# A graph-network kernel on one core: SyncE waits for the first piece of Wd before it issues the second pair's x, the gates' weights and the second adjacency

## The chip, the cores and the metric

One core of a Trainium2 chip runs the whole program. The metric is the device time of one launch in microseconds; a time given for a kernel is the median of its runs. A separate execution is profiled, and its time and its span (from the first to the last instruction that the profile shows) stand beside the median.

## What is computed

The reference takes 64 graphs of 128 nodes with 256 features each (x), and one integer adjacency matrix of 128 x 128 per graph with labels from 0 to 4. Cut to what matters:

```python
weight = mask / (jnp.sum(mask, axis=-1, keepdims=True) + 1e-8)     # one mask for each label 1..4
agg = jnp.einsum('dbmn,bnh->bmdh', weight, hid).reshape(B, N, 4 * H)
out = relu(agg @ Wd.T + bd)
r = sigmoid(out @ Wri.T + bri + hid @ Wrh.T + brh)
z = sigmoid(out @ Wzi.T + bzi + hid @ Wzh.T + bzh)
n = tanh(out @ Wni.T + bni + r * (hid @ Wnh.T + bnh))
out = (1 - z) * n + z * hid
return (out - mean) / sqrt(var + 1e-5) * gamma + beta
```

Here hid is x, and everything is float32.

## The kernel before

The 64 graphs are worked as 32 pairs. The kernel first multiplies x by Wd (the products are called y), then multiplies each label's mask with its part of y (p_bank), divides by the label's count, adds bd, and transposes the result to o. The gates come from x times the hidden-side weights (wx) and o times the input-side weights (wo). Every factor is split into a rounded part (hi) and the rest (lo), and each product is three matmul passes on TensorE (PE). ScalarE (ACT) writes the hi parts, VectorE (DVE) and GpSimd (POOL) the lo parts.

Each engine has its instruction stream written out by hand: a head for the first two pairs, steps 2 to 5 written out, six rounds of a loop of four steps, two more steps, and a tail. Engines meet through counting semaphores only. Step 2 multiplies block by block; steps 2 and 3 also form sums of weight blocks, with which the later steps need seven block products in place of eight.

All loads of the head go out at the start. SyncE's queue (SP, DMA queue q1) issues, in this order: the first pair's x (256 KB), the block of Wd for b=1, c=0 (256 KB, `load_wd(sp, 1, 0)`), the first adjacency (128 KB), the second pair's x (256 KB, line 317), the hidden-side gate weights in two parts (576 KB and 192 KB, lines 330 and 331, both counted on `wx_loaded`), and the second adjacency (128 KB, line 321). Then SyncE waits until VectorE has the lo part of the first x (`xlo0_ready`) and issues the third pair's x (into the first pair's buffer), bd, the input-side gate weights in two parts, three broadcast vectors (the last of them, line 342, goes into `x_rows`), and, after waits for masks, two more adjacencies. ScalarE's queue (DMA queue q10) carries two blocks of Wd: b=0, c=0, which raises `wd_loaded[0]` and is called the first piece here, and b=0, c=1. GpSimd's queue (q0) carries the block b=1, c=1.

What uses them first, in each engine's order: ScalarE rounds the first x (line 794), the four blocks of Wd (line 798) in the order (0,0), (0,1), (1,0), (1,1), evicts y, rounds the second x (line 833), evicts y again, and then rounds the first block of wx (line 806), for which both parts must have landed. VectorE makes two masks of the first adjacency (line 1302) between the lo parts of Wd's blocks (line 1268), later the masks of the second adjacency (line 1237), and then a sum of bias vectors (line 1327) that needs the three broadcast loads. GpSimd subtracts for the second x (line 1906) and then forms block sums of the third pair's x (lines 1885 to 1891). TensorE runs warming matmuls on zeros (line 423) until the first x and the first piece are rounded, and then the products of the first pair (line 499).

Of the kernel before, what the change touches and what calls it, by code (L numbers as in the profile page):

```python
# [38 lines left out]
def gnn_kernel(nc, x, xT, adjT, wdT, wgT, bd, vectors, out):  # L39
# [4 lines left out]
    with ctx:  # L44
# [6 lines left out]
        def sem(name):  # L51
            return ctx.enter_context(nc.semaphore(name))
# [99 lines left out]
        wd_loaded = [sem(f"wd_loaded{t}") for t in range(2 * HC)]  # L152
# [125 lines left out]
        def run_steps(eng, plain_step, step):  # L278

            for i in range(HEAD, FIRST):  # L280
                (plain_step if i < YS else step)(i, lambda n, k=1: n)
            with eng.Fori(0, ROUNDS) as rnd:
                for i in range(FIRST, FIRST + BODY):
                    step(i, lambda n, k=1: rnd * (BODY * k) + n)
            for i in range(LAST, PAIRS):
                step(i, lambda n, k=1: n)

        def has_pair(k):
            return 0 <= k < PAIRS
# [21 lines left out]
        def load_wd(eng, b, c):  # L311
            eng.dma_start(wd_f[:, c, half(b)], wdT[:, c, half(b)]).then_inc(wd_loaded[b * HC + c], 16)

        @block.sync
        def _(sp):
            def load_x(k, index):
                sp.dma_start(x_f[:, k % 2, 0:4, :], xT[index].rearrange("p (b n) -> p b n", b=4))\
                    .then_inc(x_loaded[k % 2], 16)

            def load_adj(k, index):  # L320
                sp.dma_start(adj_in[:, k % 2, :], adjT[index]).then_inc(adj_loaded[k % 2], 16)

            load_x(0, 0)
            load_wd(sp, 1, 0)
            sp.dma_start(adj_in[:, 0, :], adjT[0]).then_inc(adj_loaded[0], 16)
            load_x(1, 1)

            def load_gates(part, dst, signal):
                src = wgT[part].rearrange("p (b f) -> p b f", b=4)
                sp.dma_start(dst[:, 0:PLAIN, :], src[:, 0:PLAIN, :]).then_inc(signal, 16)  # L330
                sp.dma_start(dst[:, B12, :], src[:, PLAIN, :]).then_inc(signal, 16)

            load_gates(0, wx_f, wx_loaded)
            load_adj(1, 1)

            sp.wait_ge(xlo0_ready, 1)
            load_x(2, 2)
            sp.dma_start(bd_rows[:, :], bd.partition_broadcast(128)).then_inc(bd_loaded, 16)
            load_gates(1, wo_f, wo_loaded)
            sp.dma_start(vec_rows[:, :], vectors[0:4 * H].partition_broadcast(128)).then_inc(vec_loaded, 16)  # L340
            sp.dma_start(half_bias[:, :], vectors[4 * H:6 * H].partition_broadcast(128)).then_inc(vec_loaded, 16)
            sp.dma_start(more_vec[:, :], vectors[6 * H:8 * H].partition_broadcast(128)).then_inc(vec_loaded, 16)
            sp.wait_ge(masks_ready, D)
            load_adj(2, 2)
            sp.wait_ge(masks_ready, 2 * D)
            load_adj(3, 3)
            sp.wait_ge(xlo0_ready, 2)
            sp.wait_ge(xslo1_ready, 1)
            load_x(3, 3)

            def load_rows(k, index):
                sp.dma_start(x_rows[:, k % 2, :, :], x[index].rearrange("p (g f) -> p g f", g=2))\
                    .then_inc(rows_loaded[k % 2], 16)

            def step(i, up):
                if has_pair(i + 2):

                    sp.wait_ge(xlo_ready, up(i - 1))
                    load_x(i, up(i + 2))
                    sp.wait_ge(masks_ready, up(D * (i + 1), D))  # L360
                    load_adj(i, up(i + 2))
                k = i - LAG_GATES
                if k == 0:

                    sp.wait_ge(wdt_ready, 3)
                    sp.wait_ge(wdt_sum, 4)
                    load_rows(0, 0)
                if k == 2:

                    sp.wait_ge(wdt_ready, 4)  # L370
                    load_rows(1, 1)
                if k >= 2:
                    sp.wait_ge(from_ready, up(k - 1))
                    load_rows(k, up(k))
                j = i - LAG_NORM
                if has_pair(j):
                    sp.wait_ge(result_ready, up(2 * j + 2, 2))
                    sp.dma_start(out[up(j)].rearrange("p (g f) -> p g f", g=2), normed[:, j % 2, :, :])\
                        .then_inc(stored[j % 2], 16)

            def rows(k):
                sp.wait_ge(from_ready, k - 1)
                sp.dma_start(x_rows[:, k % 2, :, :], x[k].rearrange("p (g f) -> p g f", g=2))\
                    .then_inc(rows_loaded[k % 2], 16)

            def store(j):
                sp.dma_start(out[j].rearrange("p (g f) -> p g f", g=2), normed[:, j % 2, :, :]).then_inc(stored[j % 2], 16)

            def tail():
                rows(PAIRS - 2)  # L390
                sp.wait_ge(result_ready, 2 * (PAIRS - 3))
                store(PAIRS - 4)
                rows(PAIRS - 1)
                sp.wait_ge(late_ready, 1)
                store(PAIRS - 3)
                sp.wait_ge(late_ready, 2)
                store(PAIRS - 2)
                for g in (ODD, EVEN):
                    sp.wait_ge(end_ready[g], 1)
                    sp.dma_start(out[PAIRS - 1][:, g * H:(g + 1) * H], end_out[:, g, :]).then_inc(stored[1], 16)  # L400

            run_steps(sp, step, step)
            tail()
            sp.wait_ge(stored[0], 16 * PAIRS // 2)
            sp.wait_ge(stored[1], 16 * PAIRS // 2 + 16)
# [1737 lines left out]
```

## Time and profile before

| what | value |
|---|---|
| median of 3 runs | 501.38 us (501.15, 501.38, 502.52) |
| profiled execution, its own time | 501.12 us |
| its span | 499.3 us |
| PE busy, matmul | 488.6 us (98%) |
| PE busy, weight load | 445.3 us (89%) |
| DVE, ACT, POOL busy | 426.1 us (85%), 421.5 us (84%), 369.8 us (74%) |
| mean DMA rate over the span | 67 GB/s |
| DMA rate in the first fortieth of the span (12.5 us) | 287 GB/s |

The span is the time from the first instruction to the last one in one profiled execution. The 1.8 us between it and that execution's time lie around it. A chain of waits is followed back from the last instruction: at each step to what released it, or to the instruction before it on its engine.

### The profile page before, as it was taken

The numbers are of one execution on the slowest core, as the hardware profiler recorded it, in microseconds if no ns is written. First come the engines' busy times: TensorE is split into PE (matmuls) and PEld (weight loads), VectorE is DVE, ScalarE is ACT, GpSimd is POOL, SyncE is SP. The second block draws the span as 40 slices with busy tenths as digits, with TensorE's granted clock in tenths as the row PEclk, the third lists the DMA queues.
The fourth block names the chain that finished last, engine by engine and source line by source line (L and its number), as shares of the span: only waits on it lengthen the run. The fifth ranks groups of instructions, "written<-read, shape, count | busy, mean of one in ns | idle before, by whom it ended". The sixth has DMA issues, their size and how long they took to land.

```text
span 499.3 us, 10649 instructions
## 1 busy us (share of the span) xinstructions
PE 488.6 (98%) x2951; PEld 445.3 (89%) x2951; DVE 426.1 (85%) x1077; ACT 421.5 (84%) x819; POOL 369.8 (74%) x369
## 2 busy tenths in 40 slices
PE   8999999999999999999999999999999999999993
PEld 4899898999999999999999999999999999999992
DVE  4999989889888889888888888888988888988877
ACT  5878998888888888888898988888888888887882
POOL 3889878877777877777877777887776787775445
PEclk9999999999999999999999999999999999999997
DMA  8310322222111222111222111222211122110111
GB/s 287 139 39 1 96 75 75 74 75 75 53 37 60 74 74 74 53 53 42 74 74 74 59 46 44 71 74 74 71 44 39 66 74 74 53 42 23 43 44 63
DMA packets 20261, 33.42 MB, mean 67 GB/s; under 512 B 2256, under 2 KB 6992, under 8 KB 20240
## 3 DMA queue, kind: packets, MB, share of 16 engines
q1 hardware_dynamic: 19872, 32.38, 20.1%
q10 hardware_dynamic: 288, 0.52, 0.4%
q8 instruction: 9, 0.15, 0.1%
q0 software_dynamic: 80, 0.26, 0.1%
q14 instruction: 12, 0.10, 0.1%
HBM read 24.77 MB, written 8.39 MB: 66 GB/s over the span
## 4 chain that ended last, share of the span: by engine, by line
PE 88%; POOL 4%; DVE 3%; issue 2%; DMA 1%; ACT 1%; SPq 0%; POOLq 0%; DVEq 0%; ACTq 0%
PE y_bank L413 26%; PE alpha L413 24%; PE gamma L413 12%; PE p_bank L450 12%; PE beta L413 10%; PE t_bank L458 3%; DMA adj_in<-in_adjT 1%; PE t_bank L439 1%; POOL shared L2073 0%; POOL x_lo L2002 0%; PE y_bank L499 0%; PE mix L413 0%; POOL x_f L1887 0%; DVE wx_lo L1252 0%; POOL shared L2018 0%
## 5 line engine op out<-in xcount | busy, mean ns | idle before, releaser
L450 PE MATMUL p_bank<-y_hi,masks 128*128 128x256 f32 x256 | 66.8, 283 | 0.4 <-DVE y_lo L1262 0.2
L450 PE MATMUL p_bank<-y_lo,masks 128*128 128x256 f32 x256 | 66.5, 282 | 0.0
L2002 POOL TENSOR_TENSOR x_lo<-x_f,x_hi 128x1024 fp32r<-128x1024 f32 x27 | 65.0, 2409 | 0.0
L2007 POOL TENSOR_TENSOR y_lo<-shared,y_hi 128x512 fp32r<-128x512 f32 x28 | 36.7, 1310 | 24.0 <-ACT y_hi L1037 24.0
L1991 POOL TENSOR_TENSOR var_eps<-mean_var,ln_eps 128x2 f32<-128x2 f32 x27 | 5.3, 196 | 64.4 <-DVE mean_var L1614 64.4
L450 PEld LDWEIGHTS p_bank<-y_hi,masks 128*128 128x128 f32 x256 | 48.1, 188 | 3.0 <-issue 1.0
L450 PEld LDWEIGHTS p_bank<-y_lo,masks 128*128 128x128 f32 x256 | 48.2, 188 | 1.3
L413 PE MATMUL y_bank<-wd_hi,x_hi 128*128 128x512 f32 x112 | 46.7, 417 | 0.2 <-DVE shared L1555 0.2
L990 ACT ACTIVATE p_bank<-p_bank,ratio 128x256 f32<-128x256 f32 x112 | 45.3, 448 | 0.3 <-PE p_bank L450 0.3
L413 PE MATMUL y_bank<-wd_lo,x_hi 128*128 128x512 f32 x112 | 44.3, 396 | 0.0
L413 PE MATMUL y_bank<-wd_hi,x_lo 128*128 128x512 f32 x112 | 44.1, 394 | 0.0
L413 PE MATMUL alpha<-wx_hi,x_lo 128*128 128x384 f32 x122 | 41.3, 338 | 0.0
L413 PE MATMUL alpha<-wo_hi,o_lo 128*128 128x384 f32 x122 | 41.2, 338 | 0.0
L413 PE MATMUL alpha<-wo_hi,o_hi 128*128 128x384 f32 x122 | 41.2, 338 | 0.0
L413 PE MATMUL alpha<-wx_hi,x_hi 128*128 128x384 f32 x122 | 41.1, 337 | 0.0
L413 PE MATMUL alpha<-wx_lo,x_hi 128*128 128x384 f32 x122 | 41.0, 336 | 0.0
L413 PE MATMUL alpha<-wo_lo,o_hi 128*128 128x384 f32 x122 | 41.0, 336 | 0.0
L2014 POOL TENSOR_TENSOR shared<-x_rows,shared 128x512 f32<-128x512 f32 x28 | 36.3, 1297 | 2.9 <-ACT shared L1050 2.9
L2018 POOL TENSOR_TENSOR shared<-shared 128x512 f32<-128x512 f32 x28 | 36.5, 1305 | 2.2
L1523 DVE SCALAR_TENSOR_TENSOR out_rows<-p_bank,rcount,bd_rows 128x256 f32<-128x256 f32 x56 | 27.1, 483 | 13.0 <-PE p_bank L450 11.9
L2024 POOL TENSOR_TENSOR y_lo<-shared,y_hi 128x512 fp32r<-128x512 f32 x28 | 36.8, 1313 | 0.6 <-ACT y_hi L1063 0.6
L1997 POOL TENSOR_TENSOR o_lo<-o_sums,o_hi 128x512 fp32r<-128x512 f32 x27 | 35.0, 1298 | 0.0
(317 smaller groups left out, 1789.6 us busy)
## 6 DMA issues: line engine op xcount, KB each, us to landing
x_f<-in_xT SPq DMA_DIRECT2D x32, 256.0 KB, 2.6
x_rows<-in_x SPq DMA_DIRECT2D x32, 256.0 KB, 2.7
out<-shared SPq DMA_DIRECT2D x31, 256.0 KB, 2.0
adj_in<-in_adjT SPq DMA_DIRECT2D x32, 128.0 KB, 2.0
shared<-in_wgT SPq DMA_DIRECT2D x2, 576.0 KB, 6.3
shared<-in_wdT ACTq DMA_DIRECT2D x2, 256.0 KB, 5.2
vec_rows<-in_vectors SPq DMA_DIRECT2D x1, 512.0 KB, 6.7
shared<-in_wgT SPq DMA_DIRECT2D x2, 192.0 KB, 7.5
```

Source lines behind the costliest of these rows:

```text
L413: done = nc.tensor.matmul(dst, m, w, start=(first and t == 0), stop=(last and t == 2), skip_group_check=inside)
L450: last = nc.tensor.matmul(p_bank[:, b * H:(b + 1) * H], masks[:, k % 2, g, d, :], part[:, g, d * H:(d + 1) * H], start=first, stop=(part i ...
L458: last = nc.tensor.transpose(t_bank[:, (2 * g + c) * N:(2 * g + c + 1) * N], out_rows[:, g, c * N:(c + 1) * N], ident[:, :])
L990: nc.scalar.activation(p_bank[:, b * H:(b + 1) * H], p_bank[:, b * H:(b + 1) * H], ACT.Copy, scale=ratio[:, k % 2, g, b:b + 1]).then_inc(p ...
L1523: nc.vector.scalar_tensor_tensor(out_rows[:, g, :], p_bank[:, 0:H], rcount[:, k % 2, g, 1:2], bd_rows[:, :], ALU.mult, ALU.add).then_inc(h ...
L1991: nc.gpsimd.tensor_tensor(var_eps[:, :], mean_var[:, :, 1], ln_eps[:, :], ALU.add).then_inc(ve_ready, 1)
L1997: nc.gpsimd.tensor_tensor(*split_lo(o_lo[:, i % 2, 3:7, :], o_sums[:, 1:5, :], o_hi[:, i % 2, 3:7, :]))\
L2002: nc.gpsimd.tensor_tensor(*split_lo(x_lo[:, k % XRING, :, :], x_f[:, k % 2, :, :], x_hi[:, k % XRING, :, :])).then_inc(xlo_ready, 1)
L2007: nc.gpsimd.tensor_tensor(*split_lo(y_lo[:, EVEN, half(1)], u3_y[:, :], y_hi[:, EVEN, half(1)]))\
L2014: nc.gpsimd.tensor_tensor(from_n[:, :], x_rows[:, m % 2, :, :].rearrange("p g f -> p (g f)"), n_sb[:, :], ALU.subtract).then_inc(from_read ...
L2018: nc.gpsimd.tensor_tensor(z_part[:, :].rearrange("p (g f) -> p g f", g=2), rz_sb[:, :, 1, :], from_n[:, :].rearrange("p (g f) -> p g f", g ...
L2024: nc.gpsimd.tensor_tensor(*split_lo(y_lo[:, ODD, half(1)], u2_y[:, :], y_hi[:, ODD, half(1)]))\
```

## The change

One wait is put into SyncE's stream, and the load of the second pair's x is moved below it. SyncE now issues the first three loads, waits until the first piece of Wd (on ScalarE's queue) has landed, and only then issues the second pair's x, the two parts of the hidden-side gate weights and the second adjacency, in the order of before. All that follows in its stream stays where it is behind them. No load is added or removed, and no other engine's stream is touched.

```diff
             load_x(0, 0)
             load_wd(sp, 1, 0)
             sp.dma_start(adj_in[:, 0, :], adjT[0]).then_inc(adj_loaded[0], 16)
-            load_x(1, 1)
 
             def load_gates(part, dst, signal):
                 src = wgT[part].rearrange("p (b f) -> p b f", b=4)
                 sp.dma_start(dst[:, 0:PLAIN, :], src[:, 0:PLAIN, :]).then_inc(signal, 16)
                 sp.dma_start(dst[:, B12, :], src[:, PLAIN, :]).then_inc(signal, 16)
 
+            sp.wait_ge(wd_loaded[0], 16)
+            load_x(1, 1)
             load_gates(0, wx_f, wx_loaded)
             load_adj(1, 1)
```

## Rows read from the trace of the kernel before

**Rows 1.** The page: the chain that ended last, shares by engine.

```profile
PE 88%; POOL 4%; DVE 3%; issue 2%; DMA 1%; ACT 1%; SPq 0%; POOLq 0%; DVEq 0%; ACTq 0%
```

**Rows 2.** The chain of waits in time: start us, us, what.

```profile
1.66 5.66 DMA adj_in<-in_adjT
...
8.50 2.11 PE y_bank L499 x7
```

**Rows 3.** Issues of ScalarE's and SyncE's queues in time: start us, us, what.

```profile
0.75 0.90 ACTq L312 DMA_DIRECT2D shared<-in_wdT  x2
...
2.13 0.43 SPq L317 DMA_DIRECT2D x_f<-in_xT  x1
...
3.19 0.58 SPq L331 DMA_DIRECT2D shared<-in_wgT  x1
3.81 0.48 SPq L321 DMA_DIRECT2D adj_in<-in_adjT  x1
6.38 0.33 SPq L317 DMA_DIRECT2D x_f<-in_xT  x1
...
9.20 0.92 SPq L342 DMA_DIRECT2D x_rows<-in_vectors  x1
```

**Rows 4.** DMA issues, six narrow windows in time order: KB, us from issue to landing.

```profile
shared<-in_wdT ACTq DMA_DIRECT2D x1, 256.0 KB, 4.5
...
x_f<-in_xT SPq DMA_DIRECT2D x1, 256.0 KB, 6.5
...
shared<-in_wgT SPq DMA_DIRECT2D x1, 192.0 KB, 7.3
...
x_f<-in_xT SPq DMA_DIRECT2D x1, 256.0 KB, 5.1
...
x_rows<-in_vectors SPq DMA_DIRECT2D x1, 256.0 KB, 8.8
...
x_f<-in_xT SPq DMA_DIRECT2D x1, 256.0 KB, 2.7
```

**Rows 5.** By stretch: busy us (count) of five engines, clock, DMA share, GB/s.

```profile
0.00:6.30 6.30, 4.97 (x15) 1.86 (x15) 0.65 (x2) 2.63 (x4) 2.06 (x11) 1.00 0.63 198
...
2.50:4.50 2.00, 2.00 (x6) 0.76 (x5) 0.00 (x0) 0.67 (x2) 0.12 (x1) 1.00 0.86 224
...
6.38:10.17 3.79, 3.51 (x14) 1.89 (x12) 3.39 (x9) 2.90 (x5) 0.00 (x0) 1.00 1.04 405
```

**Rows 6.** SyncE's DMA queue (packets, MB, share): 5.3 to 6.3, then 6.3 to 7.36 us.

```profile
q1 hardware_dynamic: 152, 0.15, 45.3%
...
q1 hardware_dynamic: 144, 0.27, 66.4%
```

**Rows 7.** ScalarE, VectorE, GpSimd in time: first users of the loads [idle before <- releaser].

```profile
7.02 1.83 ACT L798 ACTIVATE wd_hi<-shared 128x512 fp32r<-128x512 f32 x3 [0.88 <-DMA shared<-in_wdT]
...
9.53 0.62 ACT L833 ACTIVATE x_hi<-x_f 128x512 fp32r<-128x512 f32 x1
...
11.15 0.51 ACT L806 ACTIVATE wx_hi<-shared 128x384 fp32r<-128x384 f32 x1
...
14.02 1.07 ACT L840 ACTIVATE x_hi<-x_f 128x1024 fp32r<-128x1024 f32 x1
...
11.96 1.70 DVE L1237 TENSOR_SCALAR masks<-adj_in 128x256 fp32r<-128x256 int32 x4
...
18.50 0.41 DVE L1327 TENSOR_TENSOR vec_rows<-vec_rows,x_rows 128x256 f32<-128x256 f32 x1
...
11.52 0.46 POOL L1885 TENSOR_TENSOR x_f<-x_f 128x128 f32<-128x128 f32 x1
...
12.92 0.59 POOL L1891 TENSOR_TENSOR x_f<-x_f 128x128 f32<-128x128 f32 x1
...
18.59 1.20 POOL L1895 TENSOR_TENSOR wo_lo<-shared,wo_hi 128x384 fp32r<-128x384 f32 x1 [0.43 <-ACT wo_hi L813]
```

**Rows 8.** DMA rate, 40 slices of 0.03 us, from 23.1 us.

```profile
GB/s 0 0 0 0 0 0 0 0 0 0 0 0 0 0 0 0 0 0 0 0 0 0 0 0 0 0 0 0 0 0 0 0 0 137 137 205 273 205 205 341
```

## The prediction, made before the changed kernel was timed

> **What bounds the kernel now.** I read the page's chain first [rows 1]. TensorE holds 88% of it, transfers 1%. One per cent of a 499.3 us span is 5.0 us, and the chain in time shows that one transfer is all of it: the first adjacency, issued at 1.66 us, lands at 7.32 us, and from 8.50 us the chain goes on with the first pair's products [rows 2]. No other load is on the chain. So a change of the loads can reach the end in two ways only: it moves that start (the first adjacency and Wd), or it makes one of the later loads so late that it enters the chain.
>
> Next I read SyncE's queue in time, and issue by issue how long each load takes to land. What the change holds back is issued at 2.13 us (second x), 3.19 (the second of the two gate parts) and 3.81 us (second adjacency, its issue ending at 4.29); the third pair's x follows at 6.38 [rows 3]. The second x lands at 2.13 + 6.5 = 8.6, the gate weights at 3.19 + 7.3 = 10.5, and the third x at 6.38 + 5.1 = 11.5 us [rows 3, 4]. The first piece of Wd, which ends the new wait, is issued by ScalarE at 0.75 and lands at 0.75 + 4.5 = 5.25 us [rows 3, 4].
>
> Then the DMA rate. The first six pieces that the start needs (first x, four blocks of Wd, first adjacency) are 5 x 256 + 128 KB = 1.44 MB. By 6.3 us 198 GB/s x 6.3 us = 1.25 MB of everything had moved [rows 5]. So at 6.3 us at least 0.19 MB of the start's own data were still missing.
>
> Which data moved, the queue table tells. From 5.3 to 6.3 us SyncE's queue moved 152 packets and 0.15 MB, 1 KB on the mean; the first adjacency's rows are 1 KB, the second x's 2 KB. From 6.3 to 7.36 it moved 144 packets and 0.27 MB [rows 6]. So the held-back loads were standing in SyncE's queue behind the adjacency and got to move only when most of the start's data was through. This is the reading on which the forecast stands.
>
> **The change, part by part.**
>
> *The wait.* Once it is over at 5.25 us, SyncE issues the second x at about 5.28 (+3.15 us), and with the spacing of before (2.13 to 3.81 to the end at 4.29 [rows 3]) the second gate part at 6.3, the adjacency at 7.0, done at 7.4. Behind it are queued the wait for the first x's lo part, which is over by 6.38 [rows 3], then the third x at 7.45 (+1.1 us), bd, the input-side gate weights, three vectors and two adjacencies, all +1.1 us. No other engine's queue is moved.
>
> *What the start gains.* On the chain stands the first adjacency, and beside it ScalarE's wait of 0.88 us for Wd's second block, over at 7.02 [rows 7]. Nothing held back stands ahead of either in a queue. Lower bound of the gain: 0. Upper bound: from 6.3 to 7.36 us SyncE's queue alone moved 0.27 MB [rows 6], and only 0.19 of all were needed; were the DMA engines one pool at 405 GB/s [rows 5], these alone would be through in 0.19 / 0.405 = 0.47 us in place of 1.06, a gain of 0.6 us. I take 0, since the 1 KB packets of [rows 6] are nearest. GpSimd's block of Wd, which does share the engines with the held-back x at the end, may land up to half a microsecond sooner; that is worth nothing, because ScalarE rounds the last three blocks back to back, 1.83 us from 7.02 on [rows 7], and takes that block last.
>
> *What the held-back loads lose.* A lone 256 KB load into an idle queue lands 2.7 us after its issue [rows 4], and its first bytes move 33 slices of 0.03 us after 23.1, within 1.0 us [rows 8]. So from 5.28 the first held-back bytes can move at 6.25 us, when 0.19 MB of the start were still to go: the DMA engines hardly run dry, and from there the queue is full as before and the rate of about 405 GB/s [rows 5] sets the landings, not the issue. Lower bound of their lateness 0; upper bound the shift of the queue's later part, 1.1 us. I take 0.1 us.
>
> *What that lateness costs.* The second x is used at 9.53, 0.9 us after its landing; the gate weights at 11.15, 0.6 us after; the second adjacency, next behind them in the queue, 0.8 us later still, at 11.96 [rows 7]. The last vector lands at 9.20 + 8.8 = 18.0 and is used at 18.50 [rows 3, 4, 7]. Only the third x has no room: GpSimd starts on it at 11.52, as it lands [rows 7]. A tenth of a microsecond there is covered by two slacks: ScalarE takes GpSimd's three sums, done at 12.92 + 0.59 = 13.5, at 14.02 only, and GpSimd itself stands idle for 0.43 us before 18.59 [rows 7]. With that cover gone, at 1.1 us, ScalarE's rounding at 14.02 would slip by some 0.6 us, and the next eviction of y behind it would stall TensorE by about 0.4. The vector at 1.1 us would cost VectorE 0.6 us at 18.50, of which I count at most 0.3 on the chain. So this part costs 0 to 0.7 us; I take 0.
>
> *Sum.* 0 + 0 + 0 on the profiled execution's 501.12 us. It lies 0.26 under the median of 501.38; I forecast 501.3 us.
>
> The Trainium skill's page "DMA: Bandwidth & Descriptors", section "Queues, rings and completion order", says that each DMA engine takes turns between queue rows and eats each row's ring in order. By that rule the adjacency gains nothing from an empty queue behind it, sum 0; by the pool above it is 0.6 us. The packet sizes of [rows 6] side with the rule; per engine nothing was read.
>
> **The rivals.**
>
> *The start gets faster (500.5 us).* From 2.5 to 4.5 us the loads moved at 224 GB/s only, while SyncE was issuing just the loads that are now held back; later they moved at 405 [rows 5]. If the issuing was what slowed ScalarE's and SyncE's first loads, its absence gives back (405 - 224) x 2.0 us = 0.36 MB, or 0.36 / 0.405 = 0.9 us, and the whole start moves with it. For it speaks that the slow stretch ends about when the issue at 3.81 does. Against it: from 6.38 to 10.17 SyncE issued seven loads and the rate stayed at 405 [rows 5]. The one-pool case above (0.6 us) is the weaker form. Both end at 500.5 to 500.8 us.
>
> *The landing goes by the issue (503.4 us, the other side).* If the 6.5 and 7.3 us that the held-back loads took were their own latency and not time spent queued, they would land that long after the later issue: the second x at 5.28 + 6.5 = 11.8 (used at 9.53), the gate weights at 6.3 + 7.3 = 13.6 (used at 11.15), and the second adjacency behind them at about 14 (used at 11.96) [rows 4, 7]. ScalarE would stand at line 833 with an eviction of y behind it, then VectorE at its masks with y's lo part behind them; TensorE needs both. These stalls overlap, the longest is about 2.0 us, and nothing later gives it back: 501.4 + 2.0 = 503.4. It decides from the point at which the second x takes over 4.2 us, or the second gate part over 4.8 us, from its issue. Against it: the lone load's 2.7 us [rows 4].
>
> The same page's section "Rules for kernel authors" advises to issue a DMA early and wait on it late so that its fixed cost is covered. Here the rule speaks against the change and for this rival. The trace agrees that a load has such a cost (2.7 us alone), but 5.28 + 2.7 = 8.0 us is still ahead of 9.53.
>
> *The third x slips into the chain (501.9 us).* The upper bounds of the last part, 0.4 at the third x and up to 0.3 at the vector, without any gain at the start. It needs the third x to land later than 12.2 us.
>
> **How the numbers follow.** No change in the end: 0.72 (501.3 us). Faster start: 0.14. Landing by the issue: 0.08. Third x in the chain: 0.06. A measurement of this kernel can tell about 0.3% from no change, which is 1.5 us and about the spread of the three runs of before (1.4 us). Faster by more than that needs more than the whole rival of the start: 0.04. Slower by more than that is the issue rival: 0.08. Within 0.3%: 0.88. The range takes in the fast start with some scatter, 500.2, and the slip of the third x with some scatter, 502.5; it leaves out the issue rival and a little at the lower end.
>
> **What would show it.** Right: the second x issued near 5.3 us and landing by 9.2; the second gate part landing by 11.0; the third x landing within 0.4 us of 11.5 though issued 1.1 us later; the first adjacency within 0.2 us of 7.3; TensorE's line 499 products again ending near 10.6 us. The fast start would show a rate well over 224 GB/s from 2.5 to 4.5 us and the first x, Wd and the adjacency landing earlier together. The issue rival would show ScalarE idle ahead of line 833 or 806 with a transfer as releaser. The prediction is wrong if a load's time to landing does not shrink by about what its issue slipped, or if the start's own loads land at other times than before.

## The result, and the profile after

The changed kernel takes 503.37 us (median of 5 runs, 503.32 to 504.25); the kernel before, on the same chip, 501.15 (median of 5, 500.82 to 502.52). The ratio is 1.0035, with a 95% interval of 1.002 to 1.005: slower by about 2 us, where no change was forecast. The profiled execution is 503.37 us with a span of 501.6, 2.3 above the span before.

The chain of waits of the kernel after, in time (start us, us, what), beside [rows 2]:

```profile
0.75 4.50 DMA shared<-in_wdT
...
5.27 0.33 SPq L317
...
7.10 5.76 DMA x_f<-in_xT
...
12.93 0.49 POOL x_f L1886
...
16.39 0.69 DVE y_lo L1263
...
19.77 1.16 DVE vec_rows L1328
...
22.67 1.99 DVE masks L1238 x4
...
25.40 1.63 PE y_bank L414 x6
```

Before, the chain left the loads at 8.50 us for TensorE's first products. Now it runs through the new wait, SyncE's issues and the third x, whose last byte comes at 12.86, then GpSimd's sums of it and ScalarE's rounding, and from 16.39 to 25.26 us through VectorE, almost without a gap. Only at 25.40 does TensorE take over; the same product began at 23.22 before. So 2.2 of the 2.3 us are lost by there.

What was issued when, SyncE's queue after (start us, us, what), beside [rows 3]:

```profile
5.27 0.33 SPq L317 DMA_DIRECT2D x_f<-in_xT  x1
...
6.12 0.43 SPq L330 DMA_DIRECT2D shared<-in_wgT  x1
...
7.10 0.43 SPq L317 DMA_DIRECT2D x_f<-in_xT  x1
...
10.93 0.47 SPq L343 DMA_DIRECT2D x_rows<-in_vectors  x1
```

And how long each took to land, the DMA issues of five narrow windows after (KB, us from issue to landing), beside [rows 4]:

```profile
shared<-in_wdT ACTq DMA_DIRECT2D x1, 256.0 KB, 4.5
...
x_f<-in_xT SPq DMA_DIRECT2D x1, 256.0 KB, 3.0
...
shared<-in_wgT SPq DMA_DIRECT2D x1, 192.0 KB, 5.7
...
x_f<-in_xT SPq DMA_DIRECT2D x1, 256.0 KB, 5.8
...
x_rows<-in_vectors SPq DMA_DIRECT2D x1, 256.0 KB, 7.1
```

The first piece of Wd lands 4.5 us after its issue, as before, and ends the wait. The second x lands at 5.27 + 3.0 = 8.3 us, a little earlier than before (8.6); the second gate part at 6.12 + 5.7 = 11.8 (before 10.5), the third x at 7.10 + 5.8 = 12.9 (before 11.5), the last vector at 10.93 + 7.1 = 18.0 as before. So the lateness begins with the gate weights and is gone again at the end of the queue.

The rate shows why. First the kernel before, then the kernel after, by stretch (us, GpSimd's busy us, clock, DMA share, GB/s), beside [rows 5]:

```profile
6.30:7.36 1.06, 0.00 (x0) 1.00 1.05 414
7.36:9.50 2.14, 0.00 (x0) 1.00 1.03 406
9.50:11.50 2.00, 1.26 (x1) 1.00 1.08 336
```

```profile
2.50:4.50 2.00, 0.12 (x1) 1.00 0.75 229
...
6.30:7.36 1.06, 0.00 (x0) 1.00 0.99 364
7.36:9.50 2.14, 0.00 (x0) 1.00 0.85 243
9.50:11.50 2.00, 1.29 (x1) 1.00 0.89 291
```

From 7.36 to 9.5 us the loads move at 243 GB/s in place of 406, though five loads have been issued. The missing (406 - 243) x 2.14 us = 0.35 MB take 0.9 us at 400 GB/s, most of the third x's lateness. The DMA engines do not mostly stand idle in that stretch: they count as busy for 0.85 of it (1.03 before), so they move 243 / 0.85 = 286 GB/s per full share in place of 406 / 1.03 = 394. The data under way took longer. From 2.5 to 4.5 us, where SyncE now issues nothing, the rate is 229 as against 224: the issuing was not what kept it low.

The engines in time, after (start us, us, engine, what, [idle before <- releaser]), beside [rows 7]:

```profile
11.87 0.53 ACT L807 ACTIVATE wx_hi<-shared 128x384 fp32r<-128x384 f32 x1 [0.88 <-DMA shared<-in_wgT]
...
12.93 0.48 POOL L1886 TENSOR_TENSOR x_f<-x_f 128x128 f32<-128x128 f32 x1 [1.67 <-DMA x_f<-in_xT]
...
14.81 1.06 ACT L841 ACTIVATE x_hi<-x_f 128x1024 fp32r<-128x1024 f32 x1 [0.79 <-POOL x_f L1892]
...
16.99 1.21 DVE L1253 TENSOR_TENSOR wx_lo<-shared,wx_hi 128x384 fp32r<-128x384 f32 x1
...
19.32 1.33 POOL L1896 TENSOR_TENSOR wo_lo<-shared,wo_hi 128x384 fp32r<-128x384 f32 x1
...
19.69 1.24 DVE L1328 TENSOR_TENSOR vec_rows<-vec_rows,x_rows 128x256 f32<-128x256 f32 x1
...
22.67 1.99 DVE L1238 TENSOR_SCALAR masks<-adj_in 128x256 fp32r<-128x256 int32 x4
22.68 1.42 POOL L1922 TENSOR_TENSOR x_lo<-x_f,x_hi 128x512 fp32r<-128x512 f32 x1 [0.59 <-ACT x_hi L854]
```

The same masks in the kernel before:

```profile
21.00 0.89 DVE L1237 TENSOR_SCALAR masks<-adj_in 128x256 fp32r<-128x256 int32 x4
```

Two things have changed. GpSimd starts 1.4 us later (11.52 before), and with it ScalarE's rounding (14.02 before). And two VectorE instructions that waited for nothing take three and two times as long: the vector sum 1.24 us (0.41 in [rows 7]) and the masks 1.99 (0.89 before), each beside a GpSimd instruction. A lo part of wx on the same chain, from 16.99, took 1.21 us; in the kernel before it began at 16.34 and took 0.66. TensorE's waits after, from 5 to 26 us (us in total, times, longest):

```profile
PE p_bank L451 <- DVE y_lo L1263: 1.1, 1, 1.1
PE t_bank L459 <- DVE out_rows L1295: 0.8, 1, 0.8
PE y_bank L414 <- DVE y_lo L1263: 0.3, 1, 0.3
```

Before, they were two of 0.2 us. The 1.1 follow from the late rounding, the 0.8 from the long vector sum and the longer lo part of wx, the 0.3 from the long masks. Set against the same products of the kernel before, TensorE is 0.65 us behind after the first wait (17.13 against 16.48), 1.6 after the second (21.90 against 20.33) and 2.2 after the third (25.40 against 23.22).

### The profile page after: what moved, and what is told of

Its sections match the earlier page's. It is cut to its first block, busy times and chain, and to the rows that moved or that the text cites. A ratio compares the mean times of both kernels' runs of the same rounds, so it can differ in the third digit from the quotient of the medians.

```text
span 501.6 us, 10649 instructions
## 1 busy us (share of the span) xinstructions
PE 489.0 (97%) x2951; PEld 445.1 (89%) x2951; DVE 429.0 (86%) x1077; ACT 421.6 (84%) x819; POOL 369.9 (74%) x369
## 4 chain that ended last, share of the span: by engine, by line
PE 91%; DVE 4%; DMA 2%; POOL 1%; issue 1%; ACT 0%; SPq 0%; POOLq 0%; DVEq 0%; ACTq 0%
PE y_bank L414 26%; PE alpha L414 25%; PE gamma L414 13%; PE p_bank L451 12%; PE beta L414 10%; PE t_bank L459 3%; DMA x_f<-in_xT 1%; PE t_bank L440 1%; DMA shared<-in_wdT 1%; DVE y_lo L1263 0%; POOL shared L2074 0%; DVE wx_lo L1253 0%; PE mix L414 0%; DVE masks L1238 0%; DVE masks L1536 0%
## 5 line engine op out<-in xcount | busy, mean ns | idle before, releaser
L1524 DVE SCALAR_TENSOR_TENSOR out_rows<-p_bank,rcount,bd_rows 128x256 f32<-128x256 f32 x56 | 27.1, 483 | 13.0 <-PE p_bank L451 12.1
```

What stands on the lines that cost most here:

```text
L1524: nc.vector.scalar_tensor_tensor(out_rows[:, g, :], p_bank[:, 0:H], rcount[:, k % 2, g, 1:2], bd_rows[:, :], ALU.mult, ALU.add).then_inc(h ...
```

## The experiments

Times are set against the kernel before, run on the same chip. A letter in an expectation is a theory that it names there or that one before it named; the text uses words.

| kernel | second x issued | GB/s, 7.36 to 9.5 us | GpSimd starts on the third x | time over before [95%] |
|---|---|---|---|---|
| before | 2.13 | 406 | 11.52 | 1 |
| wait to about 3.2 us | 3.25 | 395 | 11.77 | 1.0005 [0.9994, 1.0017] |
| wait to about 4.1 us | 4.10 | 390 | 11.67 | 1.0010 [1.0001, 1.0019] |
| second x ahead of the wait | 2.13 | 377 | 11.93 | 1.0029 [1.0017, 1.0040] |
| the change | 5.27 | 243 | 12.93 | 1.0035 [1.002, 1.005] |
| the change, third x moved up | 5.36 | 162 | 11.26 | 1.0029 [1.0016, 1.0041] |
| the change, a second wait | 5.06 | 263 | 12.95 | 1.0074 [1.0058, 1.0090] |
| before, third x moved back | 2.13 | 408 | 14.77 | 1.0088 [1.0071, 1.0105] |
| before, first adjacency moved up | 2.13 | 413 | 12.19 | 1.0027 [1.0016, 1.0038] |

**The third x moved up, in the changed kernel.**

```diff
             load_x(1, 1)
+            sp.wait_ge(xlo0_ready, 1)
+            load_x(2, 2)
             load_gates(0, wx_f, wx_loaded)
             load_adj(1, 1)
-            sp.wait_ge(xlo0_ready, 1)
-            load_x(2, 2)
```

> The changed kernel, with the third pair's x issued right behind the second pair's x, ahead of the gate weights and the second adjacency. Theory A: the whole loss of 2.2 us comes from the third x, which landed at 12.9 us in place of 11.5 and made GpSimd idle for 1.7 us; here it should be issued near 6.2 us, land before 10.5, GpSimd should not wait for it, and the time should be 501.0 to 501.8 us, although the gate weights land later still (past 12.0). Theory B: the loss comes from the gate weights and the second adjacency (ScalarE idle 0.9 us, VectorE 0.4 us): 503.4 us or more, since both land about 0.5 us later than in the changed kernel.

502.79 us against 501.45. GpSimd no longer waits for the third x, and most of the loss stays, because the gate weights have become the late ones. ScalarE, in time:

```profile
13.22 0.53 ACT L807 ACTIVATE wx_hi<-shared 128x384 fp32r<-128x384 f32 x1 [2.19 <-DMA shared<-in_wgT]
```

TensorE waits 1.0 us behind it for ScalarE's eviction. So it is not the third x as such: the gate weights, too, have less slack than the queue now loses.

**The third x moved back, in the kernel before**, behind bd and both parts of the input-side gate weights:

```diff
-            load_x(2, 2)
             sp.dma_start(bd_rows...)
             load_gates(1, wo_f, wo_loaded)
+            load_x(2, 2)
```

> The kernel before, without any hold, with the third pair's x issued behind bd and the input-side gate weights; all other loads are issued when before issued them or up to 0.4 us earlier. Theory A: the third x lands at about 13 us or later, GpSimd idles 1.5 us or more, and that alone gives the loss of the change, 503 us or more. Theory B: gate weights and second adjacency land as before, so 501.2 us.

505.34 us against 501.45, at an undisturbed rate of 408 GB/s. GpSimd, in time:

```profile
14.77 0.46 POOL L1885 TENSOR_TENSOR x_f<-x_f 128x128 f32<-128x128 f32 x1 [2.96 <-DMA x_f<-in_xT]
```

A third x that lands 3.2 us later (14.7 against 11.5) costs 3.9 us, without any wait in SyncE's queue. Lateness of this one load is enough for a loss; here it is 3.2 us, in the change 1.4.

**A shorter wait.** SyncE is released by the first, or the third, of the matmuls that warm TensorE up, at about 3.2 and 4.1 us, in place of the first piece of Wd at 5.25:

```diff
-            sp.wait_ge(wd_loaded[0], 16)
+            sp.wait_ge(held, 1)
...
+                if n == 0:
+                    warming.then_inc(held, 1)
```

> The changed kernel, with SyncE held by the first of TensorE's warming matmuls (about 3.2 us) in place of the first piece of Wd (5.25 us). Theory C: what makes the held loads late is that the queue runs empty, so that they move at 230 to 300 GB/s in place of 400; a hold that ends at 3.2 us lets their issue end at about 5.3 us, with 0.6 MB of the start's loads still queued, so the rate from 7.4 to 9.5 us stays near 400 GB/s, the third x lands within 0.3 us of 11.5 and the time is 500.9 to 501.5 us. Theory D: each load takes its own latency from the issue on: the gate weights and the adjacency land 1 us later than before (11.5 and 11.8 us), time 501.5 to 502.2 us.

> The changed kernel, with SyncE held by the third warming matmul (about 4.1 us). A step between the hold to 3.2 us (no change) and that to 5.25 us (2 us slower). Theory C (the queue must not run empty): issue ends at about 6.1 us, before the start's data is through at 7.3, so at most 0.5 us of the loss: 501.3 to 501.9 us. Theory D (latency from the issue on): half the loss, 502.0 to 502.6 us.

501.43 us against 501.45, and 501.78 against 501.5, the second just clear of no change. With the release at 3.2 us, by stretch (columns as above):

```profile
7.36:9.50 2.14, 0.00 (x0) 1.00 1.02 395
```

The loads are held back by 1.1 us, and by 2.0 in the other kernel, and the second gate part, the second adjacency and the third x land within 0.3 us of where they did, the third x at 11.67 and 11.64 us. So far the forecast's own reasoning holds. It is the third microsecond of holding that breaks it.

**Only the gates and the second adjacency held**, the second x issued ahead of the wait:

```diff
-            sp.wait_ge(wd_loaded[0], 16)
             load_x(1, 1)
+            sp.wait_ge(wd_loaded[0], 16)
```

> The changed kernel, with the second pair's x issued ahead of the wait, so that only the gate weights and the second adjacency are held to 5.25 us. 256 KB more stand in the queue when the hold ends. Theory C (the queue runs empty): the gate weights still come into a queue that empties near 7.5 us, the third x lands at 11.8 to 12.6 us, 501.8 to 503.2 us. If the second x alone were the cause: 501.4 us.

502.87 us against 501.69, with runs from 501.26 to 503.72; the profiled one is the fastest. In it the rate is 377 GB/s and the third x lands at 11.86, so with one 256 KB load more in the queue that execution lost little. Why others of the same kernel are 2 us longer their times alone don't say, so this run is only weak support.

**A second wait**, for the third x to land before bd and what follows is issued:

```diff
             load_x(2, 2)
+            sp.wait_ge(x_loaded[0], 32)
             sp.dma_start(bd_rows...)
```

> The changed kernel, in which SyncE also waits, behind the third x, until that x has landed, before it issues bd, the input-side gate weights and the vectors. Theory C1: the held loads are slow because more is issued into a queue that has run empty; without the issues behind them they should land as in the phase of the run of loads alone (five loads in 5.5 us): third x at 10.8 to 11.5 us, no wait of GpSimd, 501.0 to 502.0 us. Theory C2: they are slow because the queue was empty when they came, whatever follows: third x again near 12.9 us, time 503.3 us or more (bd and the weights are later still).

505.04 us against 501.5. With nothing issued behind them the five loads are as slow as in the changed kernel: 263 GB/s, the third x at 12.88. So their slowness does not come from what is issued behind. The whole kernel loses more than the change does, since VectorE now waits 3.3 us for bd.

**The loads by themselves.** Two kernels issue loads alone.

> Leaves out all computation: SyncE alone issues loads into an idle queue and stores zeros. Four phases, each begun when the one before has landed: twelve x of 256 KB, eight adjacencies of 128 KB, four gate parts of 576 KB, and the five held-back loads in the order of the changed kernel. If a load costs a fixed time in the issuing path whatever its size (about 0.9 us), the rates are about 280, 140 and over 390 GB/s; if the limit is bytes per second of a freshly filled queue, the first 2 us of each phase run at about 240 GB/s and the rest at 400; if issuing is never the limit, all phases reach 400 GB/s within 1 us of the first byte.

> Leaves out all computation: SyncE alone issues loads and stores zeros, in five phases, each begun when the one before has landed: six x (256 KB each) read for the first time, the same six x again, six others for the first time, four gate parts of 576 KB with six more new x behind them, and those six again. Theory G: data read for the first time is what moves slowly after an empty queue; then phases one and three show 200 to 320 GB/s for some microseconds, phases two and five reach 390 or more within 1 us of the first byte. Theory H: any load into an empty queue starts slowly, read before or not: all of one, two, three and five alike. The new x of phase four are issued while 2.3 MB are queued: near 400 GB/s if a full queue covers the slow start.

In the second, by stretch (columns as above): repeated x into an empty queue, new x into an empty queue (two stretches), and new x behind a full queue:

```profile
9.00:11.00 2.00, 0.00 (x0) 1.00 0.89 263
...
16.00:18.00 2.00, 0.00 (x0) 1.00 0.93 265
18.00:20.00 2.00, 0.00 (x0) 1.00 0.97 306
...
29.50:33.50 4.00, 0.00 (x0) 1.00 1.02 389
```

Six x into an empty queue are slow whether new or repeated: from the first issue of a phase to that of the next it took 7.4 and 7.0 us for new data, 7.0 and 6.9 for repeated. Behind a full queue new x move at 389.

In the first kernel, the twelve x at their start, the gate parts, and the five held-back loads (the first microsecond with bytes, and the rest):

```profile
1.70:3.70 2.00, 0.00 (x0) 1.00 1.05 274
...
20.00:25.00 5.00, 0.00 (x0) 1.00 1.01 401
27.00:28.00 1.00, 0.00 (x0) 1.00 0.61 80
28.00:31.50 3.50, 0.00 (x0) 1.00 1.00 379
```

None of the three expectations fits all four phases. The twelve x moved at 256 to 331 GB/s up to 7.7 us and at 401 after it. The adjacencies of 128 KB moved at 242 (14 to 17 us). But the gate parts of 576 KB, issued from 18.46 us into a queue just as empty, are at 401 from 20 us on. The five held-back loads took 5.5 us from the first issue to the last landing, where the changed kernel took 7.6 (5.27 to 12.86); the 80 GB/s hold the wait for their first bytes, and from 28 us on the rate is nearly full. So an empty queue alone does not make loads slow: it is shown for trains of x, and not for these two. Why the changed kernel's loads stay slow for longer, these runs don't explain.

**The start's three queues without the computation**, with the wait and without it:

```diff
             adj(0)
-            sp.wait_ge(wd_loaded[0], 16)
             x(1, rest)
             gates(0)
```

> All computation is left out and zeros are stored: only the loads of the start remain, on SyncE's, ScalarE's and GpSimd's queues as in the changed kernel, with its wait for the first piece of Wd (the third x waits for the first x only). Theory K (the slow rate is a matter of the queues alone: what stands in them and when): from 7.4 to 11.5 us the loads move at 230 to 300 GB/s as in the changed kernel, and the third x lands near 12.9 us. Theory L (the accesses of the computing engines slow the loads once no backlog is left): after about a microsecond of ramp the rate is 380 GB/s or more from 7.5 us on, and the third x lands at or ahead of 11.5 us.

> The same loads without the wait, as the kernel before issues them; computation left out, zeros stored. Theory K: about 390 to 410 GB/s from 6.3 to 10 us, the third x near 11.5 us, so 1.4 us ahead of the held run. Theory L: the same or more here, and the third x at most 0.5 us ahead of the held run's.

With the wait, then without it, by stretch (columns as above):

```profile
6.30:7.36 1.06, 0.00 (x0) 1.00 0.75 275
7.36:9.50 2.14, 0.00 (x0) 1.00 1.02 329
9.50:11.50 2.00, 0.00 (x0) 1.00 0.95 269
```

```profile
6.30:7.36 1.06, 0.00 (x0) 1.00 1.05 374
7.36:9.50 2.14, 0.00 (x0) 1.00 1.01 394
9.50:11.50 2.00, 0.00 (x0) 1.00 1.10 384
```

A slow stretch stays with no engine computing, and goes when the wait is taken out. The third x lands at 12.5 us with the wait and 11.26 without it, 1.2 us apart (1.4 in the real kernels), though here its issues lie further apart (7.50 and 5.16 us, against 7.10 and 6.38). So the slowness needs no computing engine. Whether the engines add to it is not shown: these are single executions, and with the wait the rate is 329 and then 269 GB/s, in the changed kernel 243 and then 291.

**GpSimd kept apart from VectorE.** Two waits keep GpSimd from starting beside the vector sum and beside the masks:

```diff
+                pool.wait_ge(bias0_ready, 1)
                 weights_o(B11)
...
+                pool.wait_ge(masks_ready, 3 * D)
                 nc.gpsimd.tensor_tensor(*split_lo(x_lo[:, 1, 4:8, :]...
-                pool.wait_ge(masks_ready, 3 * D)
```

> The changed kernel, with GpSimd made to wait for VectorE's sum of the bias vectors before its first input-side weight block, and for VectorE's masks of the third pair before its lo part of the second pair's sums. Theory E: of the loss, some 1.3 us come from VectorE's SBUF instructions that run beside GpSimd's and stretch (sum of vectors 1.24 us in place of 0.41, four masks 1.99 in place of 0.89); apart they take 0.41 and 0.89 us again, and the time is 501.8 to 502.5 us. Theory F: they stretch for another reason, or their time is hidden: 503.2 to 503.6 us.

> The kernel before with the two waits of GpSimd alone. There the two pairs of instructions do not overlap already, so nothing should change: 501.2 to 501.7 us. It is the control for the waits' own cost; over 502 us would mean that the waits cost something of their own.

In the changed kernel 502.77 us against 501.5, ratio 1.0021 [1.0011, 1.0031]; in the kernel before, as a control, 502.18 against 501.69, 1.0014 [1.0005, 1.0023]. The two long instructions are short again in the first (VectorE, in time):

```profile
20.86 0.41 DVE L1328 TENSOR_TENSOR vec_rows<-vec_rows,x_rows 128x256 f32<-128x256 f32 x1
...
23.58 0.89 DVE L1238 TENSOR_SCALAR masks<-adj_in 128x256 fp32r<-128x256 int32 x4
```

The cause of the long instructions is shown: they are long beside a GpSimd instruction and short when kept apart. It matters which begins first. In the kernel before, the sum (18.50 to 18.91) and GpSimd's instruction from 18.59 on overlap too; there VectorE began first and took 0.41, and GpSimd's took 1.20 us, against 1.02 kept apart. So the control's expectation that the two pairs don't overlap in the kernel before is not quite right. What the long instructions are worth is not settled by this pair, since the intervals of 1.0021 and 1.0035 overlap and the waits cost 0.14% by themselves; nor is the profiled execution of the first a typical one (503.75 us, the longest of its eight, its third x at 14.1 us).

**The collision alone.** The kernel before, with SyncE's issue of the first adjacency ahead of its block of Wd, and the same with the two waits:

```diff
             load_x(0, 0)
+            sp.dma_start(adj_in[:, 0, :], adjT[0]).then_inc(adj_loaded[0], 16)
             load_wd(sp, 1, 0)
-            sp.dma_start(adj_in[:, 0, :], adjT[0]).then_inc(adj_loaded[0], 16)
```

> The kernel before, with the first adjacency issued ahead of SyncE's block of Wd and nothing held back. The first adjacency is the one transfer on the chain of before; it should land near 6.3 us in place of 7.3, the block of Wd near 7.3, still before ScalarE takes it at 7.6. Then Wd's second block on ScalarE's queue (7.0) binds: gain 0.1 to 0.4 us, 501.0 to 501.4 us. If the block of Wd lands later than 7.6: no gain.

> The kernel before with the first adjacency issued second (1.3 us slower than before, its third x landing 0.6 us later than before) and the two waits of GpSimd that keep its work from running beside VectorE's sum of vectors and third masks. Theory E (a late GpSimd costs mainly by stretching VectorE's instructions): 501.3 to 501.9 us. Theory F (the lateness itself, or the start, costs): 502.6 to 503.0 us.

502.84 us against 501.5, ratio 1.0027 [1.0016, 1.0038]; with the waits 501.94 against 501.69, 1.0007 [0.9998, 1.0016]. GpSimd and VectorE in time, first without, then with the waits:

```profile
12.19 0.46 POOL L1885 TENSOR_TENSOR x_f<-x_f 128x128 f32<-128x128 f32 x1 [0.40 <-DMA x_f<-in_xT]
...
22.17 1.99 DVE L1237 TENSOR_SCALAR masks<-adj_in 128x256 fp32r<-128x256 int32 x4
```

```profile
12.20 0.46 POOL L1885 TENSOR_TENSOR x_f<-x_f 128x128 f32<-128x128 f32 x1 [0.29 <-DMA x_f<-in_xT]
...
21.93 0.89 DVE L1237 TENSOR_SCALAR masks<-adj_in 128x256 fp32r<-128x256 int32 x4
```

The expected gain did not come. The third x is late by the same 0.6 to 0.7 us in both (12.1 to 12.2 us). Where GpSimd then meets VectorE, the kernel is about 0.2% (1 us) slower than where it can't, and the two intervals only touch. By these two runs, a lateness that TensorE would hardly feel costs about a microsecond through VectorE's longer instructions. In the changed kernel the waits behind them are those that take TensorE from 0.65 to 2.2 us behind.

None of these kernels is measurably faster than the kernel before.

## Why the prediction was wrong

**The reading of the issues held.** The wait ended at 5.25 us and the second x was issued at 5.27 (forecast 5.28), the third x at 7.10 (forecast 7.45), and the second x had landed by 9.2. Two signs set for a wrong step appeared: the second gate part had not landed by 11.0, and the third x's time to landing grew, from 5.1 to 5.8 us, though it was issued 0.7 us later.

**What the start gains** was taken as 0. In the profiled execution the first adjacency landed at 7.06 us in place of 7.32, and TensorE's first product on line 500 began at 6.27 in place of 6.45: the weak form, not quite half of the 0.6 us that the prediction gave as its bound. Whether the change does that is open, since in two other runs with the same start (the second wait, GpSimd kept apart) the adjacency landed at 7.4 and 7.5. Any such gain was lost again in TensorE's first long wait.

**The step that failed** is "What the held-back loads lose": "from there the queue is full as before and the rate of about 405 GB/s [rows 5] sets the landings, not the issue", with 0.1 us taken and 1.1 us as its upper bound. Measured: from 7.36 us the rate is 243 GB/s, and the third x is late by 1.4 us, more than the bound. The loads did not go on at the rate of before: the start's data were nearly through when the held-back loads came to move, and released that late they move slowly, with computation (243 and 291 GB/s) and without it (329 and 269). A release at 4.1 us, with more of the start still to move, keeps 390 GB/s. That it is the small backlog which makes them slow fits the trains of x (256 to 331 from an empty queue, 389 behind a full one), but not the gate parts alone (401), so it is argued and not shown. A row that warned was at hand: the 224 GB/s of [rows 5] from 2.5 to 4.5 us are this kernel's own start from an empty queue, and they are there with and without SyncE's issuing. The prediction priced the first bytes (1.0 us, [rows 8]) and took the steady rate from there. Its "lone" load of 2.7 us was the first of three issued from 23.13 us on, and tells nothing of a train's rate.

The Trainium skill's page "DMA: Bandwidth & Descriptors", section "Rules for kernel authors", advises to issue a load early and wait on it late. The runs agree in direction (a wait to 5.25 us costs 2 us, one to 3.2 us nothing that can be told).

**The step after it**, "What that lateness costs", had the mechanism in part and too small a price. It put the limit at a third x later than 12.2 us, and the change's 12.9 lies beyond it. ScalarE's rounding slipped by 0.79 us (forecast 0.6 at 1.1 us of lateness), and TensorE's product behind it came 0.65 us late (forecast 0.4). The term of up to 0.3 us for the vector had the right place and the wrong cause: the last vector landed at 18.0 as before, and the sum was long since GpSimd, now late, ran beside it. Behind VectorE's long instructions TensorE waited 0.8 + 0.3 us and fell from 0.65 to 2.2 us behind, and the prediction had no term for them. Worse, it counted GpSimd's 0.43 us of idle time before 18.59 as a cover; that gap was what let the sum begin ahead of GpSimd's instruction.

The Trainium skill's page "SBUF — State Buffer", section "Who interferes with whom", says that a VectorE instruction with two inputs in SBUF contends with a GpSimd instruction that reads SBUF, that the port pair they share is an exclusive lock, and that the order of issue decides which of them is held up. The trace agrees: GpSimd's instruction ends at 19.32 + 1.33 = 20.65 us, and the sum, begun at 19.69, ends at 20.93, 0.28 us later; in the kernel before, where the sum began first, it took its 0.41. The same section says that transfers don't contend with the computing engines; the slow stretch without any computation (329 and 269 GB/s) agrees.

**The rivals.** The rival that decided is the third x in the chain, with 2 us for its 0.6. The landing by the issue gave almost the measured time (503.4), by a mechanism that didn't happen: the times to landing shrank from 6.5 to 3.0 and from 7.3 to 5.7 us, none of the three loads landed where it said (second x 8.3, not 11.8; gates 11.8, not 13.6; adjacency 12.2, not 14), and ScalarE's wait for the gates, 0.88 us, the sign set for this rival, reached no wait of TensorE of its own.

**Left open**: what makes the loads slow, and why it lasts some 4 us after the wait, in the changed kernel and in its loads alone (e.g. 269 GB/s from 9.5 to 11.5 us), while the same five loads recover within 1 us when all queues have stood idle. It is not for the most part idle engines, which are busy for 0.85 to 1.02 of these stretches. Nothing was read per DMA engine. Open too is why the runs of the kernel with the second x ahead of the wait lie 2 us apart.

## What to carry to other kernels

Price a held-back load by the lowest rate that the trace shows where little is queued, not by the steady rate, and try several release times: here 3.2 and 4.1 us cost little or nothing, and 5.25 cost 2 us. Before calling a lateness covered, look at what the late engine will then run beside: a gap that an engine loses may have been what let another's instruction go first and stay short.

## What the hardware showed that was not expected

- From an empty queue, x of 256 KB moved at 256 to 331 GB/s for six microseconds before they reached 401, repeated data as slowly as new; gate parts of 576 KB were at 401 about 1.5 us after their first issue. Behind a full queue x moved at 389.
- Released at 5.25 us, the held-back loads moved at 243 and 291 GB/s for 4 us (329 and 269 without computation) while the DMA engines counted as busy for 0.85 to 1.02 of the time.
- The vector sum on VectorE took 1.24 us in place of 0.41, and four masks 1.99 in place of 0.89, beside GpSimd's instructions; where VectorE began first, the sum stayed at 0.41 and GpSimd's instruction took 1.20 in place of 1.02. VectorE's y_lo, which reads PSUM, stayed at 0.68 to 0.69 throughout.
- 0.6 us of lateness of the third x (12.1 against 11.5) came to 1.3 us of time where GpSimd's work moved beside VectorE's, and to 0.25 with the two kept apart; the two intervals only touch.
